# An attention block with a four-layer feed-forward branch on 8 cores: first two token blocks through V's weights together, weights in halves of whole rows, w3 read from a 2-byte copy, stores of K and Q issued by ScalarE

## The chip, the cores and the metric

The kernel runs on all 8 cores of one Trainium2 chip. The time of a run is the device time of its slowest core, in microseconds. Each core works alone on its own half of one of four sequences (2048 tokens of its own, and the 2048 others of the same sequence for keys and values); no data passes between cores. Engines are named as in the profile: PE is TensorE, DVE is VectorE, ACT is ScalarE, POOL is GpSimd, SP is SyncE. Each issues its instructions in program order.

## The reference

The input is normalised (layer norm over 1024 channels), and two branches are added to it:

```
xn = layernorm(x)                                  # x: 4 x 4096 x 1024
x + attn(xn) + ffn(xn)

attn: q, k: 32 heads of 32 channels; v: 16 heads of 64
      aw = softmax(q k^T);  aw = aw[first half] - lam * aw[second half]   (16 pairs)
      a = aw v;  a = a * rsqrt(mean(a*a) + 1e-5) * g * (1 - LAMBDA_INIT);  out a @ Wo.T
ffn:  h = silu(xn w1.T * s1) * (xn w2.T * s2)      # 1024 -> 4096
      h = gelu(h h1.T * s);  h = gelu(h h2.T * s)  # 4096 -> 4096, twice
      out h w3.T * s                               # 4096 -> 1024
```

## The kernel before

The program of a core has three stages.

**Projections.** The 4096 tokens are cut in 32 tiles of 128 (`xt`, a ring of four buffers) and 8 blocks of 512 tokens (four tiles each); blocks 0 to 3 are the core's own. A tile is loaded by SP (`load_x`), its mean and variance are taken on DVE (`stats_dve`, L1354 to L1357), `rstd_act` on ACT makes the reciprocal deviation (L1232, L1234), `norm_dve` writes the normalised tile `xnb` in bf16 (L1366), `turn_pe` transposes it on PE (L997), and `turn_act` copies it out of PSUM to the block (L1243). Load `j` waits until tile `j - 4` has been normalised. Every block is multiplied by V's and K's weights, the first four by Q's too: 8 groups of 8 matmuls for each of V, K and Q, each group into one of four PSUM banks `ppj` (L1163). DVE copies V groups to the staging buffer `stg` (L1397), ACT the K and Q groups (L1263); for K and Q, DVE squares the copy (L1406) and PE sums the squares (`stat_pe`, L1010). A finished `stg` is stored to DRAM scratch by SP (V at L941, K and Q at L956, two DMAs). The order of the groups and the places at which the next tile is turned (`turn_after`) are the same on every engine: block 0 is V, K, Q; each later one K, Q, V. DVE and ACT do in one go, at such a place for tile `t`: the normalising of tile `t+1`, the statistics of tile `t+2`, and for ACT the reciprocal deviation of `t+2` and the copy of tile `t`. They wait there in program order if the tile isn't in.

The weights are float32 in DRAM and bf16 in SBUF, so POOL issues their loads (the DMA converts, queue q0). Those of V lie in `wbuf[0]` and `wbuf[1]`, K's in `wbuf[2]` and `wbuf[3]`, Q's in `bufX`. Each of the tensors of V and K is two pieces of 128 x 4096 (four of the eight groups of 128 input channels each), and each piece comes in two DMAs of half the output channels: `by_half` cuts 512 of each 1024 columns, so that a row is four runs of 512 elements, 2048 bytes read and 1024 written. The first V group waits for both first halves (`s_wv`), the third for the second ones.

**Gate.** 32 output tiles of w1 and w2 (`pM`, L1205), multiplied by silu on ACT and DVE. Their weights come as 16 transfers `w12m` of 1 MiB in SBUF, through the five buffers `wbuf` used as a ring. Three quarters of the result go to DRAM scratch `a_s`.

**Attention and feed-forward.** A planner (class `Plan`) writes out beforehand one fixed order for each engine, in which the attention's matmuls (`psM`, `psL`, `psR` L1105, `psV` L1122) stand between those of the feed-forward branch (`psF`: h1 and h2 at L1037, w3 at L1047), chunk by chunk of 512 tokens, four in all. A feed-forward weight transfer is one ring buffer `wbuf`: 128 x 4096, 2 MiB of float32 read and 1 MiB of bf16 written, issued by POOL (L841) when the buffer that it takes is free (`fetch_wait`). For h1 and h2 one buffer serves one group of 32 matmuls. For w3 a "slab" serves 8 matmuls of each of four groups, and a group of w3 needs four slabs one after the other: the first four slabs (output half 0) become free during the last of their four groups, eight matmuls apart, and the next group needs the slabs of output half 1 at the same pace.

## Time and profile before

| | us |
|---|---|
| median of 3 runs (lowest, highest) | 3927.49 (3921.65, 4089.25) |
| the profiled execution, its own time | 3930.18 |
| its span on the slowest core (core 4) | 3928.6 |
| spans of the 8 cores | 3893.5 to 3928.6 |
| projections, gate, rest, on core 4 | to about 369, to about 820, to the end |

PE is busy 97% of the span and carries most of the chain that ended last. Where it is busy it mostly works on matmuls of 512 columns, which follow one another; so what can be read from the profile is mainly where PE stands still or runs at the lower clock, and what it then waits for. All rows are of core 4.

### The profile page before, as it was taken

The numbers are of one execution on the slowest core, as the hardware profiler recorded it, in microseconds if no ns is written. First come the engines' busy times: TensorE is split into PE (matmuls) and PEld (weight loads), VectorE is DVE, ScalarE is ACT, GpSimd is POOL, SyncE is SP. The second block draws the span as 40 slices with busy tenths as digits, with TensorE's granted clock in tenths as the row PEclk, the third lists the DMA queues.
The fourth block names the chain that finished last, engine by engine and source line by source line (L and its number), as shares of the span: only waits on it lengthen the run. The fifth ranks groups of instructions, "written<-read, shape, count | busy, mean of one in ns | idle before, by whom it ended". The sixth has DMA issues, their size and how long they took to land.

```text
span 3928.6 us, 62214 instructions; the slowest of 8 cores (3893.5 to 3928.6 us)
## 1 busy us (share of the span) xinstructions
PE 3807.9 (97%) x21634; PEld 1522.9 (39%) x21634; DVE 2798.8 (71%) x1912; ACT 2706.0 (69%) x2687; POOL 177.4 (5%) x343
## 2 busy tenths in 40 slices
PE   5999999999999999999999999999999889999998
PEld 2444444433333333333333333333333333333333
DVE  3444111168888888887888887888888878888882
ACT  2332111158888887788888876888888768888880
POOL 1000000000000000000000000000000000000000
PEclk9999999999999999999999999999999999999999
DMA  8445423266766667786666678666666767666666
GB/s 157 108 119 110 103 61 71 61 126 127 129 131 126 128 129 164 162 158 132 126 128 130 124 172 182 127 135 130 127 128 132 165 146 151 130 129 125 132 120 153
DMA packets 167356, 510.10 MB, mean 130 GB/s; under 512 B 15344, under 2 KB 70640, under 8 KB 127120
## 3 DMA queue, kind: packets, MB, share of 16 engines
q0 software_dynamic: 51328, 333.60, 49.0%
q1 hardware_dynamic: 115728, 172.53, 15.1%
q8 instruction: 185, 3.03, 0.3%
q14 instruction: 115, 0.94, 0.1%
HBM read 789.19 MB, written 50.33 MB: 214 GB/s over the span
## 4 chain that ended last, share of the span: by engine, by line
PE 90%; DMA 7%; issue 1%; ACT 1%; DVE 1%; POOL 0%; SPq 0%; ACTq 0%; DVEq 0%; POOLq 0%
PE psF L1037 45%; PE psV L1122 11%; PE pM L1205 11%; PE psM L1105 8%; PE ppj L1163 6%; PE psF L1047 5%; DMA wb<-w3m 2%; DMA wb<-h1m 1%; PE psF L1064 1%; DMA xt<-x 1%; PE psF L1076 1%; DMA vb<-v_scr 1%; DMA wb<-wvm 1%; DMA kb<-k_scr 1%; ACT e L1306 1%
## 5 line engine op out<-in xcount | busy, mean ns | idle before, releaser
L1484 DVE TENSOR_TENSOR acc<-acc,e 128x2048 f32<-128x2048 f32 x832 | 1904.7, 2289 | 139.4 <-ACT e L1311 84.3
L1306 ACT ACTIVATE e<-psM,biasb 128x1536 bf16<-128x1536 f32 x1024 | 1576.7, 1540 | 456.7 <-PE psL L1105 235.4
L1037 PE MATMUL psF<-xn_own,wb 128*128 128x512 bf16 x4096 | 975.0, 381 | 12.1 <-DMA wb<-h1m 12.1
L1037 PE MATMUL psF<-bufX,wb 128*128 128x512 bf16 x4096 | 970.3, 381 | 7.3 <-DMA wb<-h1m 7.3
L1037 PEld LDWEIGHTS psF<-xn_own,wb 128*128 128x128 bf16 x4096 | 362.2, 98 | 502.5 <-issue 134.3
L1037 PEld LDWEIGHTS psF<-bufX,wb 128*128 128x128 bf16 x4096 | 363.8, 98 | 496.6 <-issue 124.9
L1122 PE MATMUL psV<-e,vb 128*64 128x512 bf16 x4096 | 496.1, 385 | 2.1 <-DMA vb<-v_scr 2.0
L1205 PE MATMUL pM<-xn_own,wb 128*128 128x512 bf16 x2048 | 442.3, 379 | 1.0 <-DVE stg L1397 0.6
L1105 PE MATMUL psM<-qb,kb 32*128 32x512 bf16 x3072 | 402.6, 386 | 15.7 <-ACT e L1306 7.4
L1311 ACT ACTIVATE e<-psR,biasb 128x512 bf16<-128x512 f32 x512 | 348.4, 680 | 0.1
L1311 ACT ACTIVATE e<-psL,biasb 128x512 bf16<-128x512 f32 x512 | 348.2, 680 | 0.1
L1280 ACT ACTIVATE t0b<-pM,scl 128x1024 f32<-128x1024 f32 x64 | 71.3, 1114 | 359.6 <-PE pM L1205 359.6
L1122 PEld LDWEIGHTS psV<-e,vb 128*64 128x64 bf16 x4096 | 212.2, 110 | 262.8 <-issue 107.7
L1205 PEld LDWEIGHTS pM<-xn_own,wb 128*128 128x128 bf16 x2048 | 200.2, 98 | 242.8 <-issue 1.6
L1520 DVE TENSOR_SCALAR gst<-psF,scl 128x512 f32<-128x512 f32 x256 | 191.4, 747 | 135.0 <-PE psF L1037 133.1
L1105 PEld LDWEIGHTS psM<-qb,kb 32*128 32x128 bf16 x3072 | 100.1, 91 | 448.6 <-issue 448.6
L1105 PE MATMUL psL<-qb,kb 32*128 32x512 bf16 x512 | 198.1, 387 | 0.0
L1105 PE MATMUL psR<-qb,kb 32*128 32x512 bf16 x512 | 198.1, 387 | 0.0
L1482 DVE TENSOR_TENSOR acc<-e 128x2048 f32<-128x2048 bf16 x64 | 146.5, 2289 | 46.8 <-ACT e L1311 46.2
L1449 DVE SCALAR_TENSOR_TENSOR astg<-pM,scl,t0b 128x1024 bf16<-128x1024 f32 x32 | 41.1, 1283 | 174.6 <-PE pM L1205 172.4
L1488 DVE TENSOR_TENSOR accb<-acc,e 128x2048 bf16<-128x2048 f32 x64 | 146.5, 2289 | 13.9 <-ACT e L1311 7.3
L1452 DVE SCALAR_TENSOR_TENSOR bufX<-pM,scl,t0b 128x512 bf16<-128x512 f32 x32 | 24.0, 751 | 174.8 <-PE pM L1205 174.8
(106 smaller groups left out, 2164.1 us busy)
## 6 DMA issues: line engine op xcount, KB each, us to landing
wb<-h1m POOLq DMA_DIRECT2D x128, 1024.0 KB, 9.4
wb<-h2m POOLq DMA_DIRECT2D x128, 1024.0 KB, 8.6
kb<-k_scr SPq DMA_DIRECT2D x128, 256.0 KB, 4.9
vb<-v_scr SPq DMA_DIRECT2D x128, 256.0 KB, 5.4
wb<-w3m POOLq DMA_DIRECT2D x32, 1024.0 KB, 10.4
xt<-x SPq DMA_DIRECT2D x32, 512.0 KB, 7.7
wb<-w12m POOLq DMA_DIRECT2D x16, 1024.0 KB, 9.0
a_scr<-astg SPq DMA_DIRECT2D x32, 384.0 KB, 8.2
```

Of the source, the lines that this page charges most:

```text
L1037: t = pe.matmul(pf, wbuf[slot][:, 128 * n:128 * (n + 1)], src_of(kind, c)[:, 512 * n:512 * (n + 1)], start=(n == 0), stop=(n == 31))
L1047: t = pe.matmul(pf, src_of(kind, c)[:, 512 * n + 128 * tt:512 * n + 128 * (tt + 1)], wbuf[slot][:, 512 * (n % 8):512 * (n % 8 + 1)], start ...
L1105: t = pe.matmul(ps, kb[32 * k:32 * (k + 1), o:o + 128], qb[32 * k:32 * (k + 1), :], start=True, stop=True, tile_position=(32 * k, 0))
L1122: t = pe.matmul(psV[64 * m:64 * (m + 1), :], vb[:, o:o + 64], ee[:, e0:e0 + 512], start=(j == 0 and par == 0), stop=(j == PU - 1 and par = ...
L1163: t = pe.matmul(pp, lhs, rhs, start=(ic == 0), stop=(ic == 7))
L1205: t = pe.matmul(pp[:, 512 * cc:512 * (cc + 1)], wbuf[slot][:, o:o + 128], xn_own[:, x0:x0 + 512], start=(ic == 0), stop=(ic == 7))
L1306: act.activation(eb[i % NE][:, 0:1536], psM, AF.Exp, bias=biasb[:, h:h + 1]).then_inc(s_exp, 1)
L1311: act.activation(eb[i % NE][:, 1536:2048], psR if i % 2 == 0 else psL, AF.Exp, bias=biasb[:, h:h + 1]).then_inc(s_exp, 1)
L1482: dve.tensor_add(acc, eb[(i - 1) % NE], ee).then_inc(s_add, 1)
L1484: dve.tensor_add(acc, acc, ee).then_inc(s_add, 1)
L1488: dve.tensor_add(accb, acc, ee).then_inc(s_add, 1)
L1520: dve.tensor_scalar(gst[m % 3][:, o:o + 512], pf, ssc[:, a:a + 1], None, OP.mult).then_inc(s_evict, 1)
```

## The change

Five things are changed; the planner and the order of the third stage are as before.

1. The projections are cut into 7 phases instead of 8 blocks. Phase 0 holds blocks 0 and 1: V of block 0, V of block 1, then K and Q of block 0, K and Q of block 1. Later phases are the blocks 2 to 7 as before. In phase 0 the tiles of block 1 are turned after groups 1, 3, 5 and 7, those of block 2 after 15, 24, 33 and 42.
2. Weights of Q, K and V are laid out by output half: `wbuf[0]` holds all 1024 input channels of V's first 512 outputs, and so on. Each is one DMA of 128 whole rows, 16384 bytes read and 8192 written, and a group waits for one of them.
3. POOL copies w3 once, during the gate stage, from float32 to a bf16 tensor `w3_b` in DRAM: eight DMAs, one after each of the w12 loads 4 to 11. The w3 slabs are then loaded from it.
4. The loads of the slabs wait for those eight copies.
5. The stores of K and Q are issued by ACT right after its last copy of the eight, instead of by SP.

```diff
@@ build
-    wq_d = D("wqm", [128, 8192], F32, kind="ExternalInput").ap()
+    wq_d = D("wqm", [2, 128, 4096], F32, kind="ExternalInput").ap()
+    w3_b = D("w3_b", [8, 128, 4096], BF16, kind="Internal").ap()
...
+    def phase_groups(ph):
+
+        if ph == 0:
+            v0, kq0 = block_groups(0)
+            v1, kq1 = block_groups(1)
+            return v0 + v1 + kq0 + kq1
+        v, kq = block_groups(ph + 1)
+        return kq + v
...
-    def turn_after(b, n):
-        every = len(proj_groups(b)) // 4
+    def turn_after(ph, n):
+        if ph == 0:
+            return n in (1, 3, 5, 7, 15, 24, 33, 42)
+        every = len(phases[ph]) // 4
         return n % every == every // 2 - 1
...
@@ fetch_src
-            return w3_d[4 * key[2] + key[3]]
+            return w3_b[4 * key[2] + key[3]]
@@ gpsimd_program
-        for src, first, early in ((wv_d, 0, s_wv), (wk_d, 2, s_wk)):
-            for half in range(2):
-                for n in range(2):
-                    pool.dma_start(by_half(wbuf[first + n], 4, half), by_half(src[n], 4, half)).then_inc(
-                        early if half == 0 else s_w[first + n], 16)
+        for n in range(4):
+            src = wv_d[n] if n < 2 else wk_d[n - 2]
+            pool.dma_start(wbuf[n], src).then_inc(s_w[n], 16)
         for half in range(2):
-            pool.dma_start(by_half(bufX[:, 0:8192], 8, half), by_half(wq_d, 8, half)).then_inc(
-                s_wq[half], 16)
+            pool.dma_start(bufX[:, 4096 * half:4096 * (half + 1)], wq_d[half]).then_inc(s_wq[half], 16)
...
             pool.dma_start(wbuf[slot], w12_d[k]).then_inc(s_w[slot], 16)
+            if 4 <= k < 12:
+                pool.dma_start(w3_b[k - 4], w3_d[k - 4]).then_inc(s_w3b, 16)
         for k, (key, _) in enumerate(plan.fetch):
             fetch_wait(pool, 20 + k)
+            if key[0] == "s":
+                pool.wait_ge(s_w3b, 128)
@@ scalar_program
                     act.activation(stg[slot][:, 512 * a:512 * (a + 1)], ppj[i % 4], AF.Copy,
                                    scale=QK_SCALE).then_inc(s_kqcopy, 1)
+                    if i + 1 == end_of[(b, kind)]:
+                        act.wait_ge(s_kqcopy, n_kqcopy[i + 1])
+                        for e in range(2):
...
+                            act.dma_start(dst, part).then_inc(s_stg[slot], 16)
```

The two places on which most of the argument rests, as the engines' instructions stand. First SP at the start of the program, where the tile loads (`xt`) and the stores of V (`v_scr`) and K (`k_scr`) stand in one row. Before:

```order
L851 DMA xt<-x 128x1024 x8
L941 DMA v_scr<-stg 128x16x256
L851 DMA xt<-x 128x1024 x2
L956 DMA k_scr<-stg 64x8x512 x2
L851 DMA xt<-x 128x1024
```

And now:

```order
L859 DMA xt<-x 128x1024 x10
L949 DMA v_scr<-stg 128x16x256
L859 DMA xt<-x 128x1024
L949 DMA v_scr<-stg 128x16x256
L859 DMA xt<-x 128x1024 x8
```

Ten tile loads instead of eight stand ahead of the first store of V, the second store of V comes one load later, and no store of K or Q stands between the loads.

Second DVE at the same place, from the end of the opening piece (statistics of tile 5, in `xt1`) on: `CAST` is the copy of a V group, `BN_STATS` the statistics of a tile, `TENSOR_SCALAR xnb` its normalising. Before:

```order
L1357 BN_AGGR lnst1<-lnst1 128x2
L1397 CAST stg0<-ppj0 128x8x64
L1397 CAST stg0<-ppj1 128x8x64
L1397 CAST stg0<-ppj2 128x8x64
L1366 TENSOR_SCALAR xnb2<-xt1,lnst1 128x1024
L1354 BN_STATS lnst2<-xt2 128x6
L1355 BN_STATS lnst2<-xt2 128x6
L1357 BN_AGGR lnst2<-lnst2 128x2
L1397 CAST stg0<-ppj3 128x8x64
L1397 CAST stg0<-ppj0 128x8x64
```

And now:

```order
L1398 CAST stg0<-ppj1 128x8x64
L1367 TENSOR_SCALAR xnb2<-xt1,lnst1 128x1024
L1355 BN_STATS lnst2<-xt2 128x6
L1356 BN_STATS lnst2<-xt2 128x6
L1358 BN_AGGR lnst2<-lnst2 128x2
L1398 CAST stg0<-ppj2 128x8x64
L1398 CAST stg0<-ppj3 128x8x64
L1367 TENSOR_SCALAR xnb0<-xt2,lnst2 128x1024
L1355 BN_STATS lnst3<-xt3 128x6
L1356 BN_STATS lnst3<-xt3 128x6
```

The statistics of tiles 6, 7, 8 and 9 now stand after two copies each, among the first eight copies, where before only those of tile 6 did; copy of group 4 stands behind tile 7, of group 6 behind tile 8, of group 8 behind tile 9.

## Rows read from the trace of the kernel before

**Rows 1.** The page: busy time and share of the span of each engine.

```profile
PE 3807.9 (97%) x21634; PEld 1522.9 (39%) x21634; DVE 2798.8 (71%) x1912; ACT 2706.0 (69%) x2687; POOL 177.4 (5%) x343
```

**Rows 2.** Windows of first stage: length, busy PE, PEld, DVE, ACT, POOL, clock, DMA share, GB/s.

```profile
0.00:27.00 27.00, 4.05 (x32) 3.10 (x32) 12.92 (x23) 6.51 (x14) 13.00 (x32) 1.00 0.95 206
...
69.50:84.50 15.00, 0.15 (x2) 0.10 (x1) 2.11 (x5) 2.75 (x6) 0.00 (x0) 0.66 0.24 65
84.50:148.60 64.10, 62.81 (x308) 28.55 (x308) 27.58 (x56) 19.43 (x38) 0.00 (x0) 0.97 0.41 107
148.60:370.00 221.40, 218.51 (x1122) 102.08 (x1120) 103.10 (x195) 63.55 (x120) 0.97 (x2) 1.00 0.41 108
```

**Rows 3.** Waits of PE over the whole span: total us, times, longest.

```profile
PE psF L1047 <- DMA wb<-w3m: 29.0, 10, 5.6
PE psF L1037 <- DMA wb<-h1m: 19.3, 3, 7.3
```

**Rows 4.** Timeline of the start, several engines: start, us, instruction, idle before and its releaser.

```profile
19.48 1.01 PE L997 MATMUL ptr<-identb,xnb 128*128 128x128 bf16 x8 [2.17 <-DVE xnb L1366]
21.76 0.69 DVE L1354 BATCH_NORM_STATS2 lnst<-xt 128x6 f32<-128x512 f32 x1 [2.54 <-DMA xt<-x]
...
27.57 6.45 PE L1163 MATMUL ppj<-wb,xn_own 128*128 128x512 bf16 x16 [7.08 <-DMA wb<-wvm]
...
36.36 3.23 PE L1163 MATMUL ppj<-wb,xn_own 128*128 128x512 bf16 x8 [2.35 <-DMA wb<-wvm]
...
50.34 15.48 SPq L851 DMA_DIRECT2D xt<-x  x2
...
79.97 0.69 DVE L1354 BATCH_NORM_STATS2 lnst<-xt 128x6 f32<-128x512 f32 x1 [14.69 <-DMA xt<-x]
...
83.72 1.36 SPq L956 DMA_DIRECT2D k_scr<-stg  x2
...
84.39 0.59 PE L1010 MATMUL pstat<-sqb,band 128*128 128x512 bf16 x1 [14.85 <-DVE sqb L1406]
```

**Rows 5.** DMA queues from 32 to 48 us: packets, MB, share of 16 engines.

```profile
q0 software_dynamic: 2288, 2.28, 111.6%
```

**Rows 6.** DMA queues from 1580 to 1605 us, h1 and wo loads beside K and V loads.

```profile
q0 software_dynamic: 519, 3.86, 89.7%
q1 hardware_dynamic: 519, 0.94, 11.8%
```

**Rows 7.** DMA queues from 1485 to 1490 us, loads of 4096-byte packets alone.

```profile
q1 hardware_dynamic: 466, 1.70, 100.9%
```

**Rows 8.** DMA queues from 370 to 820 us, the gate stage.

```profile
q0 software_dynamic: 2846, 20.83, 27.8%
```

**Rows 9.** POOL's issues of w3 slabs at the first chunk's end.

```profile
1504.65 0.53 POOL L841 DMA_DIRECT2D wb<-w3m  x1 [32.45 <-PE psF L1047]
1506.81 0.53 POOL L841 DMA_DIRECT2D wb<-w3m  x1 [1.63 <-PE psF L1047]
1510.82 0.53 POOL L841 DMA_DIRECT2D wb<-w3m  x1 [3.48 <-PE psF L1047]
```

**Rows 10.** Timeline of PE at the first chunk's end.

```profile
1516.24 0.38 PE L1047 MATMUL psF<-wb,bufX 128*128 128x512 bf16 x1 [1.09 <-DMA wb<-w3m]
...
1523.58 3.15 PE L1047 MATMUL psF<-wb,bufX 128*128 128x512 bf16 x7 [5.02 <-DMA wb<-w3m]
```

**Rows 11.** Windows of PE at the four chunk ends: length, busy, clock, DMA share, GB/s.

```profile
1521.00:1535.00 14.00, 10.05 (x36) 0.52 1.00 189
2300.00:2314.00 14.00, 8.05 (x38) 0.76 1.03 157
3088.00:3106.00 18.00, 13.16 (x62) 0.72 0.97 202
3865.00:3890.00 25.00, 15.95 (x58) 0.73 0.88 181
```

**Rows 12.** Waits of PE at the last chunk's end, 3830 to 3929 us.

```profile
PE psF L1047 <- DMA wb<-w3m: 9.1, 3, 3.7
```

More of the change, by code:

```diff
@@ L625, in proj_groups @@
         q = [("q", g, 0) for g in range(8)] if b < 4 else []
-        return v + k + q if b == 0 else k + q + v
-    proj = [(b, n, *g) for b in range(8) for n, g in enumerate(proj_groups(b))]
+        return [(b, *x) for x in v], [(b, *x) for x in k + q]
+    def phase_groups(ph):
[5 more added lines that the diff above has]
+        return kq + v
+    NPH = 7
+    phases = [phase_groups(ph) for ph in range(NPH)]
+    proj = [g for ph in range(NPH) for g in phases[ph]]
     NPROJ = len(proj)
     def count(kinds, upto):
-        return sum(p[2] in kinds for p in proj[:upto])
+        return sum(p[1] in kinds for p in proj[:upto])
     n_vcopy = [count("v", i) for i in range(NPROJ + 1)]
@@ L670, in stat_order, with kq_index @@
         return out
-    stat_at = [stat_order(b) for b in range(8)]
-    proj_at = [sum(len(proj_groups(k)) for k in range(b)) for b in range(8)]
-    kq_at = [n_kqcopy[proj_at[b]] for b in range(8)]
-    def kq_index(b, n):
-        return n_kqcopy[proj_at[b] + n]
+    stat_at = [stat_order(gs) for gs in phases]
+    proj_at = [sum(len(gs) for gs in phases[:ph]) for ph in range(NPH)]
+    def kq_index(ph, n):
+        return n_kqcopy[proj_at[ph] + n]
     def ring(k, of):
@@ L932, in sync_program @@
             turned += 1
-        for b in range(8):
-            for n, (kind, a, dh) in enumerate(proj_groups(b)):
-                i = proj_at[b] + n + 1
+        for ph in range(NPH):
+            for n, (b, kind, a, dh) in enumerate(phases[ph]):
+                i = proj_at[ph] + n + 1
                 if i == end_of[(b, kind)]:
@@ L943, in sync_program @@
                                          s_stg[slot], 16)
-                    else:
-                        sp.wait_ge(s_kqcopy, n_kqcopy[i])
-                        for e in range(2):
-                            src = stg[slot][64 * e:64 * (e + 1), :].rearrange(
-                                "p (g t) -> p g t", g=8)
-                            if kind == "k":
-                                dst = k_s.rearrange("(g e) p t -> e p g t", e=2)[e][
-                                    64 * (b % 2):64 * (b % 2 + 1), :,
-                                    512 * (b // 2):512 * (b // 2 + 1)]
-                            else:
-                                dst = q_s.rearrange("(g e) p t -> e p g t", e=2)[e][
-                                    :, :, 512 * b:512 * (b + 1)]
-                            sp.dma_start(dst, src).then_inc(s_stg[slot], 16)
-                if turn_after(b, n) and turned < 32:
+                if turn_after(ph, n) and turned < 32:
                     load_x(sp, turned + 3)
@@ L1013, in build @@
     max_no, stat_no = {}, {}
-    for b in range(8):
-        for now in stat_at[b]:
+    for ph in range(NPH):
+        for now in stat_at[ph]:
             for n in now:
-                kind, g, _ = proj_groups(b)[n]
-                stat_no[(b, n)] = len(stat_no) + 1
+                b, kind, g, _ = phases[ph][n]
+                stat_no[(ph, n)] = len(stat_no) + 1
                 if g == 7:
@@ L1130, in tensor_program @@
         turned = 4
-        for b in range(8):
-            blk = block(b).rearrange("p (c t) -> p c t", c=8)
-            for n, (kind, a, dh) in enumerate(proj_groups(b)):
-                i = proj_at[b] + n
+        for ph in range(NPH):
+            for n, (b, kind, a, dh) in enumerate(phases[ph]):
+                blk = block(b).rearrange("p (c t) -> p c t", c=8)
+                i = proj_at[ph] + n
                 pp = ppj[i % 4]
@@ L1253, in scalar_program @@
         turned = 4
-        for b in range(8):
-            for n, (kind, a, dh) in enumerate(proj_groups(b)):
-                i = proj_at[b] + n
+        for ph in range(NPH):
+            for n, (b, kind, a, dh) in enumerate(phases[ph]):
+                i = proj_at[ph] + n
                 if kind != "v":
@@ L1385, in vector_program @@
         turned = 4
-        for b in range(8):
-            last = len(proj_groups(b)) - 1
-            for n, (kind, a, dh) in enumerate(proj_groups(b)):
-                i = proj_at[b] + n
+        for ph in range(NPH):
+            last = len(phases[ph]) - 1
+            for n, (b, kind, a, dh) in enumerate(phases[ph]):
+                i = proj_at[ph] + n
                 st = stage_of[(b, kind)]
```

97 lines of the change are left out of this document (47 added, 50 removed).

## The prediction

> **What bounds the kernel now.** The page first: PE is busy 97% of the span [rows 1], 3807.9 of 3928.6 us, DVE 71%, ACT 69%. So a change can give back only the 121 us in which PE stands, and what it loses where its clock is low. The waits of PE come next [rows 3]: 29.0 us for w3 slabs and 19.3 us for h1 weights; the rest of what matters lies at the start [rows 4]: 7.1 and 2.35 us for V's weights and 14.85 us in the middle of Q's groups. The last is put down to DVE's squares, but those wait for ACT, and ACT and DVE stand in order behind the statistics of tile 8, whose load landed at 79.97 us, 29.6 us after its issue at 50.34. That load was issued right behind the store of V. The windows show the same: 15 us almost without PE from 69.5, then 64.1 us until 148.6, when block 1 ends [rows 2]. Fourth, the ends of the four chunks [rows 9 to 12]: w3 slabs issued 2 to 4 us apart, PE waiting for them, and the clock granted at 0.52 to 0.76 on average right there, 1.2 instead of 2.4 GHz for a part of the stretch, each time after PE had stood.
>
> **Prices of a packet.** Shares of 16 engines times 16 times the stretch, over the packets, give the engine time of one. Weights in 1024-byte packets (2048 read): 1.116 x 16 x 16 / 2288 = 0.125 us [rows 5]. Weights in 8192-byte packets (16384 read): 0.897 x 16 x 25 / 519 = 0.691 us, and the K and V packets beside them (2048 bytes) 0.118 x 16 x 25 / 519 = 0.091 us [rows 6]. Float32 packets of 4096 bytes without conversion: 1.009 x 16 x 5 / 466 = 0.173 us [rows 7]. Per byte read the last two are equal (16384 / 0.691 = 23.7 kB a us, 4096 / 0.173 = 23.7), per byte written they are not (11.9 against 23.7). I conclude that the reading sets the price, and that an 8192-byte packet without conversion costs 2 x 0.173 = 0.346 us. Second, rows 6 have 519 packets of each queue although they are so different in length: with both queues full, an engine takes one packet of each in turn.
>
> The Trainium skill ("DMA: Bandwidth & Descriptors", section "Where 436 GB/s comes from") names as one ceiling the ports through which bytes enter SBUF. Were that the bound here, the bytes written would set the time, and a slab from the 2-byte copy would take as long as now; the rows above speak against it, and it is the second rival below.
>
> **V's weights and the start.** Whole rows: the 6 MiB of V, K and Q are 768 packets of 0.691 us instead of 6144 of 0.125: 33 instead of 48 us of the 16 engines. They start at about 8 us as before. But in turn with these long packets a tile of x (8 packets an engine) takes 8 x (0.691 + 0.173) = 6.9 us as long as weights are streaming, and so does each weight DMA. I follow both:
> - Tile 3 is under way when the weights begin and is in by about 16; tile 4 by 23, 5 by 30, 6 by 37, 7 by 44, 8 by 51, 9 by 58, at which time the weights (six pieces and one of w12, 7 x 6.9 = 48 us) are in too. V's halves land at about 16 and 23, K's at 30 and 37, Q's at 44 and 51: all before they are wanted.
> - PE can begin when tile 3 is turned, which was at 19.48 to 20.5 [rows 4]; it began at 27.57. I take 20.5, so 7 us are won at once. The first three groups take 3.2 us each as now (6.45 us for two, 3.23 for one [rows 4]).
> - Then it is DVE's order that counts. Copy of group 2 stands behind the statistics of tile 6 (37 + 1.4 us), copy of group 4 behind tile 7, copy of group 6 behind tile 8, copy of group 8 behind tile 9. A group may start when the one four before it is copied: group 6 at 39, group 8 at 48, group 10 at 53, group 12 at 60. Four more groups bring V of both blocks to its end at 67.
> - 32 groups of K and Q follow. From 148.6 to 370 us there are 112 groups in 221.4 us [rows 2], 1.98 us each with their sums of squares and turns: 63 us. Phase 0 ends at 130.5 where block 1 ended at 148.6: 18 us. For low clock after the short stands in front of groups 6 to 12 and for small waits like those in the stretch to 148.6 (1.3 us) I take off 3: **15 us won**. Bounds: if the tiles come as fast as in the run before (tile 4 in at 21.76 [rows 4]) no DVE wait is left, V ends at about 56 and 28 us are won. If V's store delays tile 10 as it did tile 8, by up to 14.85 us, nothing is won.
>
> Tiles 8 and 9 now are ahead of V's store in SP's row; tile 10 is behind it and is wanted only at group 15, when the weight queue is empty. SP's second load at 50.34, which took with the first 15.48 us to issue, has no counterpart.
>
> **Stores of K and Q on ACT.** 12 pairs, 1.36 us of issue each on SP [rows 4], so 16 us more on ACT, which is busy 63.55 of 221.4 us there [rows 2]. Behind an issue on ACT stand its next copy and tile copies; PE needs a copied bank only three groups later, 5.9 us. Nothing on the path. For SP it takes away waits that in the first stage cost PE nothing after 148.6 (2.9 us idle of 221.4 [rows 2]): at most those 3 us. I take 0.
>
> **The copy of w3.** Eight DMAs, 2 MiB read each, at the price above 8 x 5.5 = 44 us of 450 in a stage where the weight queue is used 27.8% [rows 8], and PE's list of waits names no w12 load. They stand behind w12 loads that were issued well ahead; the next w12 load waits behind a copy at most 6 us, with some 28 us between loads. If that cover were gone it would be 8 x 5.5 = 44 us. I take 0. The new wait ahead of the first slab is met some 700 us earlier.
>
> **The w3 slabs.** A slab takes 8 x (0.691 + 0.091) = 6.3 us now, and 8 x (0.346 + 0.091) = 3.5 us from the copy. Three follow one another at a chunk's end [rows 9], so they land 2.8, 5.6 and 8.4 us earlier. At the first end the first and second were late by 1.09 and 5.02 us [rows 10]: both gone. The second and third ends wait together with the first 29.0 - 9.1 = 19.9 us [rows 3, 12], on average 3.3 a slab for two slabs: gone. At the last end no attention stands between the matmuls, and PE wants a slab every 1.7 us (8 matmuls; 1122, short transposes among them, took 218.51 us [rows 2], 0.195 each): it waited 9.1; the first wait falls from 3.7 to 0.9, and the next two are 3.5 - 1.7 = 1.8 each. 4.5 us stay. The clock: low time is twice (1 - clock) times the window [rows 11]: 13.4, 6.7, 10.1 and 13.5 us, 43.7 in all, of which PE stood a part. If it stood there all its 23.8 us of the windows, half of the rest was lost, 10 us; if none, 22. The standing lies mostly ahead of the fall, I take 15. Sum: 29.0 + 15 - 4.5 - 1.5 (clock that stays) = 38, and with a little h1 slab wait left behind, **38 us won**. Bounds 20 (half of the slabs still late) and 51 (29 + 22). What is late next is the h1 weights after them, 19.3 us [rows 3]; they are triggered by the last slabs' release, move along with PE, and are not shortened.
>
> **The sum.** 3930.18 - 15 - 38 = 3877 against the profiled execution's own time. That one is 2.7 us above the median of the three; **3875 us** is predicted. What a measurement of this kernel can tell from no change is about 2%, 79 us; 53 us is less.
>
> **Rivals.**
> 1. *More than the sum:* the start wins its 28, and shorter slabs also relieve the loads of h1, K and V behind them (19.3 us for h1, with its clock some 12 more). For it: the queue moves less just before these. Against: at these places it streams h1 and wo, which are converted as before. 28 + 44 + 25: 3833 us, over 2% faster.
> 2. *The slab's time doesn't fall,* since bytes written count, or latency. Rows 10 to 12 stay as they are; only the start wins: 3915 us. Against it: the prices per byte above.
> 3. *Slower: ACT is held by its own stores.* SP was held 14.5 us in issuing one tile load behind V's store, while packets stood in its queue [rows 4]. If each of the 12 pairs holds ACT that long, PE stands 14.5 - 5.9 = 8.6 us each, 103 us, less the 53: 3927 + 50 = 3977 us or so. It makes the kernel slower from 5.9 + 53 / 12 = 10.3 us a pair on. Against it: at 83.72 two K stores took 1.36 us with the queue empty, and ACT's queue will hold only its own stores, a pair every 16 us or more.
> 4. *The start gives nothing* (tile 10 late): 3890 us.
>
> **Chances.** The forecast 0.62, rival 1 0.10, rival 2 0.11, rival 3 0.03, rival 4 0.14. From the bounds: the forecast alone reaches from 3852 to 3900. The range 3845 to 3905 holds it and rival 4, and leaves out rivals 1, 2 and 3 with what they are worth, some 0.22. Faster by over 2% (below 3849) 0.10, within 2% 0.88, slower by over 2% 0.02.
>
> **What would show it.** In the changed profile: first V group at 20 to 21 us; DVE waiting for `xt` four times between 30 and 58 us, some 5 us each; no stand of 15 us about 70; phase 0 over at about 131 and the gate begun at about 354 instead of 369. ACT's K and Q stores under 2 us a pair. PE's waits for `w3_b` slabs at most 6 us in total, nearly all at the last chunk's end, its waits for h1 about 19. The clock at the first three ends at 1.0. The prediction is wrong if tiles keep coming every 4 us while weights stream (start wins more), if w3 slabs still land 16 us after issue, or if h1's waits grow by what w3's lose, the stall being handed on.

## The result, and the profile after

| | before | after |
|---|---|---|
| median, us (lowest, highest) of 42 runs each | 3939.82 (3921.65, 4615.01) | 3913.01 (3905.44, 4592.92) |
| ratio after to before | | 0.9958, 95% interval 0.9946 to 0.9971 |
| span of the profiled execution, slowest core | 3928.6 | 3911.2 (core 3) |

The ratio is worth 16 us (0.0042 x 3927.5), where 53 were forecast, and 3913 us lies outside the range of 3845 to 3905. Both columns, and the medians of some experiments below, contain runs with a lower clock on one die; the ratios leave these out, and all comparisons here go by them and by the profiled executions.

The page of the changed kernel, to be held against [rows 1]: busy time of the engines, then the group of the gate's matmuls in its list of the costliest groups, which names the idle time before them last.

```profile
PE 3794.9 (97%) x21634; PEld 1520.5 (39%) x21634; DVE 2797.8 (72%) x1912; ACT 2705.7 (69%) x2687; POOL 176.5 (5%) x347
...
L1193 PE MATMUL pM<-xn_own,wb 128*128 128x512 bf16 x2048 | 445.2, 381 | 26.8 <-DVE astg L1450 25.4
```

PE still stands 116 us. The waits of PE, in total, number and longest, against [rows 3]:

```profile
PE ptr L992 <- DVE xnb L1367: 33.8, 8, 10.3
PE pM L1193 <- DVE astg L1450: 25.4, 1, 25.4
PE psF L1032 <- DMA wb<-h1m: 17.3, 4, 8.0
...
PE psF L1042 <- DMA wb<-w_b: 1.4, 3, 0.9
```

The wait for w3 slabs (now from `w_b`) is down from 29.0 to 1.4 us. In its place stands one wait that was nowhere before: PE waits once, 25.4 us, in the middle of the gate stage, for DVE's write to the staging buffer `astg`. Windows of the changed kernel, with the columns of [rows 2], show the stages on core 3:

```profile
20.00:67.50 47.50, 29.53 (x136) 13.54 (x136) 19.19 (x34) 8.46 (x18) 0.00 (x0) 0.89 1.00 209
...
370.00:820.00 450.00, 424.16 (x1954) 191.56 (x1953) 82.97 (x98) 69.55 (x64) 11.64 (x22) 0.97 0.53 93
```

From 20 to 67.5 us PE works 29.5 of 47.5 us. In the gate stage it loses 25.8 of 450 us, and its clock is 0.97 on average. So that one core doesn't decide, here are the same marks as means over the 8 cores, from the first and last matmul of each stage, and the sums of PE's waits and of its time at the low clock (1.2 GHz):

| us, mean of 8 cores | before | after | after - before | forecast |
|---|---|---|---|---|
| gate stage begins | 369.6 | 364.3 | -5.3 | -15 |
| length of the gate stage | 442.7 | 467.4 | +24.7 | 0 |
| length of the third stage | 3090.2 | 3059.5 | -30.7 | -38 |
| waits for w3 slabs | 25.8 | 1.4 | -24.4 | -24.5 |
| waits for h1 weights | 12.3 | 14.1 | +1.8 | 0 |
| low clock: projections, gate, third stage | 16.2, 0, 56.9 | 10.7, 23.0, 29.7 | | |

**The gate stage** is read from four views. The chain of work that ended last in the changed kernel, from 366 us (start, us, what):

```profile
366.12 57.46 another core or an unknown queue
...
428.75 20.78 DMA a_scr<-astg
...
451.05 69.08 PE pM L1193 x307
```

What the profile can't name for 57.46 us is shown by SP's own instructions (start, us, instruction):

```profile
365.68 0.38 SPq L949 DMA_DIRECT2D v_scr<-stg  x1
423.69 0.51 SPq L882 DMA_DIRECT2D qb<-q_scr  x1
...
428.75 78.86 SPq L965 DMA_DIRECT2D a_scr<-astg  x8
```

SP issues the last store of V at 365.68 and then stands in `wait_scratch`, the wait for all stores of the projections, before it loads Q, K and V for the attention. Only behind these loads, in SP's row, come the stores `a_scr` of the gate's result. `astg` has three slots; DVE's fourth output tile needs the first slot stored. DVE waited for it 39.7 us, PE's four banks were full, PE stood. The store of V took 57.9 us to land after the change and 30.6 before (issues of 355 to 430 us: form, number, KB, median us from issue to landing; after, then before):

```profile
v_scr<-stg SPq DMA_DIRECT2D x1, 1024.0 KB, 57.9
```

```profile
v_scr<-stg SPq DMA_DIRECT2D x1, 1024.0 KB, 30.6
```

Why it took so long is in POOL's issues of the changed kernel:

```profile
365.00 2.13 POOL L841 DMA_DIRECT2D wb<-w12m  x4 [353.76 <-PE ppj L1152]
367.08 0.55 POOL L843 DMA_DIRECT2D w_b<-w3m  x1
395.10 0.56 POOL L841 DMA_DIRECT2D wb<-w12m  x1 [27.47 <-PE pM L1193]
395.65 0.51 POOL L843 DMA_DIRECT2D w_b<-w3m  x1
```

Four w12 loads take 4 x 8 x 0.69 = 22 us of the queue, and with the packets of the store between them they kept it busy until about 395. Now a copy stands behind them, and when it ends the next load and the next copy are there. The queues in two stretches, before (395 to 400), then after (395 to 400, 405 to 410, 420 to 424 us): packets, MB, share of 16 engines.

```profile
q1 hardware_dynamic: 1564, 0.79, 53.1%
q0 software_dynamic: 44, 0.23, 24.5%
```

```profile
q0 software_dynamic: 20, 0.57, 103.1%
q1 hardware_dynamic: 18, 0.01, 0.9%
...
q0 software_dynamic: 96, 0.83, 105.0%
q1 hardware_dynamic: 96, 0.05, 4.7%
...
q1 hardware_dynamic: 1057, 0.53, 44.2%
```

The store is 2048 packets of 512 bytes on q1. While q0 has work the numbers of both queues are equal (20 and 18, 96 and 96): one packet of each in turn, so the store gets on at q0's pace. Before, a gap in q0 let 1564 of them through in 5 us; after, the gap came some 23 us later. From 395 to 400 us q0's packets are nearly all of the copy (0.57 MB in 20), and on average one costs 1.031 x 16 x 5 / 20 = 4.1 us, six times a weight packet.

The Trainium skill ("DMA: Bandwidth & Descriptors", section "Queues, rings and completion order") says that an engine goes round its queues and takes a packet from each; the equal counts agree.

**The start.** DVE's waits for a tile of x in the changed kernel, and PE's groups of V (to be held against [rows 4]):

```profile
22.76 0.69 DVE L1355 BATCH_NORM_STATS2 lnst<-xt 128x6 f32<-128x512 f32 x1 [5.54 <-DMA xt<-x]
```

```profile
26.28 1.01 PE L992 MATMUL ptr<-identb,xnb 128*128 128x128 bf16 x8 [7.80 <-DVE xnb L1367]
27.09 4.95 PE L1152 MATMUL ppj<-wb,xn_own 128*128 128x512 bf16 x16
...
69.05 7.07 PE L1152 MATMUL ppj<-wb,xn_own 128*128 128x512 bf16 x32 [2.64 <-DVE stg L1398]
```

DVE waits at 22.76, 29.85, 37.86, 45.87, 53.63, 58.89 and 66.51 us, a tile every 7 to 8 us while weights stream. The one at 22.76 is tile 3, the next ones are tiles 4 to 9. PE begins V at 27.09, hardly earlier than before (27.57), and ends V of both blocks at 76. What was won is the short middle: the stand of 14.85 us near 84 us is gone. By the means over the cores the first 48 groups of the stage were done at 140.0 us instead of 147.1, and of these 7 us 5.3 were left when the gate stage began.

**The ends of the chunks.** Windows at or near the places of [rows 11], the first, third and fourth end, with the columns of [rows 2]:

```profile
1516.00:1536.00 20.00, 20.00 (x125) 7.61 (x124) 18.96 (x13) 17.26 (x17) 1.58 (x3) 1.00 0.39 114
...
3088.00:3106.00 18.00, 16.34 (x90) 5.88 (x89) 17.41 (x11) 14.52 (x16) 1.58 (x3) 0.91 0.84 267
3860.00:3885.00 25.00, 24.12 (x118) 10.37 (x117) 7.70 (x11) 3.23 (x4) 0.53 (x1) 1.00 0.65 209
```

At the first and the last end PE hardly stands any more and its clock is 1.00, where it had been 0.52 and 0.73. At the third end it still stands 1.7 us, and the clock is 0.91, where it had been 0.72. A slab landed 6.4 us after issue (median of 32), before 10.4. Queue q0 from 3860 to 3866 us, while slabs come from the copy (packets, MB, share of 16 engines):

```profile
q0 software_dynamic: 329, 2.41, 96.4%
```

That is 0.964 x 16 x 6 / 329 = 0.28 us a packet; 0.346 was forecast, and with conversion it was 0.691.

### The profile page after: what moved, and what is told of

It reads as the page before. It is cut to its first block, busy times and chain, and to the rows that moved or that the text cites. A ratio compares the mean times of both kernels' runs of the same rounds, so it can differ in the third digit from the quotient of the medians.

```text
span 3911.2 us, 62248 instructions; the slowest of 8 cores (3885.0 to 3911.2 us)
## 1 busy us (share of the span) xinstructions
PE 3794.9 (97%) x21634; PEld 1520.5 (39%) x21634; DVE 2797.8 (72%) x1912; ACT 2705.7 (69%) x2687; POOL 176.5 (5%) x347
## 4 chain that ended last, share of the span: by engine, by line
PE 88%; DMA 5%; DVE 3%; issue 2%; another core or an unknown queue 1%; ACT 1%; SPq 0%; DVEq 0%; ACTq 0%; POOLq 0%
PE psF L1032 46%; PE psV L1117 11%; PE pM L1193 10%; PE psM L1100 8%; PE ppj L1152 6%; PE psF L1042 4%; DVE acc L1485 2%; DMA wb<-h1m 1%; DMA xt<-x 1%; PE psF L1059 1%; PE psF L1071 1%; DMA vb<-v_scr 1%; DMA kb<-k_scr 1%; DMA a_scr<-astg 1%
## 5 line engine op out<-in xcount | busy, mean ns | idle before, releaser
L1032 PEld LDWEIGHTS psF<-bufX,wb 128*128 128x128 bf16 x4096 | 363.6, 98 | 497.8 <-issue 125.8
L1193 PE MATMUL pM<-xn_own,wb 128*128 128x512 bf16 x2048 | 445.2, 381 | 26.8 <-DVE astg L1450 25.4
L1100 PE MATMUL psM<-qb,kb 32*128 32x512 bf16 x3072 | 401.1, 385 | 15.8 <-ACT e L1307 8.7
## 6 DMA issues: line engine op xcount, KB each, us to landing
wb<-w12m POOLq DMA_DIRECT2D x16, 1024.0 KB, 11.3
```

The source lines that it names most:

```text
L1032: t = pe.matmul(pf, wbuf[slot][:, 128 * n:128 * (n + 1)], src_of(kind, c)[:, 512 * n:512 * (n + 1)], start=(n == 0), stop=(n == 31))
L1100: t = pe.matmul(ps, kb[32 * k:32 * (k + 1), o:o + 128], qb[32 * k:32 * (k + 1), :], start=True, stop=True, tile_position=(32 * k, 0))
L1193: t = pe.matmul(pp[:, 512 * cc:512 * (cc + 1)], wbuf[slot][:, o:o + 128], xn_own[:, x0:x0 + 512], start=(ic == 0), stop=(ic == 7))
```

## The experiments

All ratios are to the kernel before, measured beside it on the same chip. The experiments ran on three chips, on which the kernel before took 3932.5, 3928.2 and 3925.4 us (medians of the times that the ratio uses), so times of different chips are compared by their ratios. The stage marks are means over 8 cores of one execution, as above. Edits are against the changed kernel unless said otherwise.

### Copies later

```diff
-            if 4 <= k < 12:
-                pool.dma_start(w3_b[k - 4], w3_d[k - 4]).then_inc(s_w3b, 16)
+            if k >= 8:
+                pool.dma_start(w3_b[k - 8], w3_d[k - 8]).then_inc(s_w3b, 16)
```

> The changed kernel with one edit: the eight copies of w3 stand behind the w12 loads 8 to 15 instead of 4 to 11. Theory: the changed kernel lost what it had won because SP stands in wait_scratch until V's last store has landed (57.9 us after issue instead of 30.6), since the first two copies fill the gap in the weight queue in which that store used to drain; SP's first a_scr store is then late, and DVE and PE stand 25 us. Then with late copies V's last store lands about 30 us after issue, PE's 25 us wait for astg is gone, the gate stage takes 443 to 446 us, and the kernel 3885 us (25 less than the changed one). Rival: the copies cost engine time of the DMA wherever they stand (32768-byte packets of 4.5 us ahead of the a_scr stores); then the wait comes back later in the stage and the kernel takes 3900 to 3911 us.

Measured: 3891.57 us (median of 5), ratio 0.9894 (0.9880 to 0.9908), 25 us better than with the early copies (0.0064 x 3927.5). The gate stage is 442.7 us long on all cores, PE's wait for `astg` and the low clock there are gone, and V's store landed 30.4 us after issue.

This is what the theory said. The eight copies are all still made. What they cost in the changed kernel is where they stood, not that they are made.

### No copy at all

```diff
-            return w3_b[4 * key[2] + key[3]]
+            return w3_d[4 * key[2] + key[3]]
...
-            if 4 <= k < 12:
-                pool.dma_start(w3_b[k - 4], w3_d[k - 4]).then_inc(s_w3b, 16)
...
-            if key[0] == "s":
-                pool.wait_ge(s_w3b, 128)
```

> The changed kernel without the copy of w3; slabs come from the float32 w3 as before. What is left is the new start, the new weight layout and ACT's stores. Theory: the gate stage is back at 443 us, the waits for w3 (23 to 29 us a core) and the low clock at the chunk ends are back, and the kernel takes some 3922 us, 5 us under the kernel before: that is what the first stage is worth. The difference to the run with late copies is what the 2-byte slabs are worth: 32 to 40 us. Rival: the slabs are worth less than 20 us, and the third stage became shorter for another reason (then this kernel takes 3905 or less).

Measured: 3914.68 us (6 runs), ratio 0.9947 (0.9929 to 0.9966); gate begins at 365.2, gate stage 442.7, third stage 3082.3. PE's waits for w3 and h1 on its slowest core:

```profile
PE psF L1038 <- DMA wb<-w3m: 26.6, 8, 6.5
PE psF L1028 <- DMA wb<-h1m: 14.6, 4, 5.3
```

Both numbers of the theory missed: it had 3922 us, and 32 to 40 us for the slabs. Against the kernel with late copies, on the same chip, the ratio is 21 us worse, and the third stage is 16.1 us longer. This can be added up: w3 waits +21.7, half of 13.0 us more at low clock +6.5, h1 waits -6.1, V loads (`psV`) -3.6, `accb` -2.7; sum 15.8. So some 12 of the 28 us won at the slabs are given back at the next loads, for which PE now arrives sooner.

One thing stays unexplained. This kernel's third stage has the same instructions in the same order as that of the kernel before, and is yet 8 us shorter (3082.3 against 3090.2). The traces show where: PE spent 11.1 us less at the low clock (45.8 against 56.9) and waited 1.5 us less for w3 and 2.1 for h1. Why, they don't show. So by its ratio this kernel, with the new start and no copy, is 21 us faster than the kernel before, though its gate stage begins only 4.4 us sooner.

### SP free of the wait

Copies stay early; SP's wait for the stores and its six loads move to the 17th output tile of the gate, behind the first stores of `a_scr`.

```diff
-        wait_scratch(sp)
-        load_q(sp, 0)
...
         for ot in range(32):
+            if ot == 16:
+                wait_scratch(sp)
+                load_q(sp, 0)
...
```

> The changed kernel with the copies where they are, but SP's wait for the scratch stores and its first six loads of Q, K and V stand behind the sixteenth a_scr store instead of ahead of the first. Theory (SP held in order): the first a_scr stores are issued when their tile is done, so PE's wait of 25 us falls to at most 8 (the stores still stand behind V's store in SP's queue, which empties at about 423 us); 3886 to 3895 us. Rival (the DMA engines themselves are too busy with the copies): the wait stays 20 us or more, 3905 to 3915 us.

Measured: 3892.27 us (5 runs), ratio 0.9895 (0.9881 to 0.9909), the same as with late copies. V's store took 58.7 us to land, as long as in the changed kernel, and SP's row no longer stands behind it (SP's issues):

```profile
367.16 0.38 SPq L949 DMA_DIRECT2D v_scr<-stg  x1
383.81 112.74 SPq L966 DMA_DIRECT2D a_scr<-astg  x9
```

The gate stage is 442.7 to 444.6 us. A late store alone costs next to nothing; what costs is the row of instructions behind its wait.

### Copies in shorter packets

Each copy as two DMAs of half rows: packets of 4096 bytes written instead of 32768, 256 of them a copy instead of 32.

```diff
-                pool.dma_start(w3_b[k - 4], w3_d[k - 4]).then_inc(s_w3b, 16)
+                for h in range(2):
+                    pool.dma_start(w3_b[k - 4][:, 2048 * h:2048 * (h + 1)],
+                                   w3_d[k - 4][:, 2048 * h:2048 * (h + 1)]).then_inc(s_w3b, 16)
```

> The changed kernel with each copy of w3 cut in two DMAs of half rows: packets of 4096 bytes written instead of 32768, sixteen an engine and copy instead of two, the same bytes and the same places. Theory (no gap in the weight queue before V's store is through): packets of the store get more turns, but the queue stays full until about 415 us; V's store still lands 45 us or more after issue, PE waits 15 to 25 us, 3900 to 3911 us. Rival (it is the length of the 32768-byte packets that holds the store): it lands in 35 us or less, PE's wait falls under 8 us, 3885 to 3893 us.

Measured: ratio 0.9955 (0.9939 to 0.9971), as the changed kernel (7 runs, the lowest 3912.95 us). V's store landed after 58.1 us, and PE waited as before on its slowest core:

```profile
PE pM L1195 <- DVE astg L1452: 23.8, 1, 23.8
```

So it is not the length of single packets but that q0 has no gap. The counts agree. The store has 2048 / 16 = 128 packets an engine. Four w12 loads, two copies and one more w12 load have 32 + 32 + 8 = 72 an engine when the copies are in short packets and 32 + 4 + 8 = 44 when they are in long ones: too few turns either way. With short packets 1168 of the store's packets, 73 an engine, had gone by 421 us, and the rest went in the gap behind.

### V's, K's and Q's weights in short packets

Against the kernel with late copies: each of the six loads as four DMAs of 1024 columns.

```diff
+        for n in range(6):
...
+            for c in range(4):
+                last = s_w[n] if n < 4 else s_wq[n - 4]
+                pool.dma_start(dst[:, 1024 * c:1024 * (c + 1)],
+                               src[:, 1024 * c:1024 * (c + 1)]).then_inc(
+                                   last if c == 3 else s_wp[n], 16)
```

> The kernel with late copies; besides, each of the six loads of V's, K's and Q's weights is four DMAs of 1024 columns: packets of 2048 bytes written instead of 8192, the same bytes. Theory (an engine takes one packet of each queue in turn, so long weight packets hold up the tiles of x): tiles land every 3 to 4 us instead of every 7 to 8 while weights stream, PE waits for the turned tiles (ptr, 33 us in the late-copy run) 15 us or less, the gate stage begins about 355 us instead of 365, and the kernel takes 3880 us. Rival (the tiles are held by the bytes that all queues share, or by the chain of normalising): tiles come as before, nothing changes, 3892 us.

Measured: ratio 0.9931 (0.9909 to 0.9953) against the 0.9894 (0.9880 to 0.9908) it started from. It rests on five times that spread from 3889.2 to 3910.3 us, so no loss is shown, and no gain either. The gate stage begins at 372.6 us as a mean of 8 cores, but on two of them the granted clock was 0.81 from 44 to 204 us, except near 80 us, where every core's fell to 0.5 (windows from 90 to 200 us of core 7, then of core 5):

```profile
90.00:200.00 110.00, 109.09 (x452) 46.87 (x451) 35.20 (x74) 32.92 (x61) 0.00 (x0) 0.81 0.29 76
```

```profile
90.00:200.00 110.00, 107.47 (x539) 49.39 (x537) 43.89 (x90) 35.41 (x66) 0.00 (x0) 1.00 0.38 100
```

Cores 6 and 7 began the gate stage at 386.4 and 384.8 us, the other six at 366.9 to 369.6, on average 368.2; that is still 3 us later than with long packets, not 10 sooner as the theory had it. The tiles come early, and the standing moves elsewhere (PE, then DVE, then SP, on core 7; core 1 has the same waits, 8.47 and 12.68 us, and an issue of 18.88):

```profile
21.69 5.08 PE L1159 MATMUL ppj<-wb,xn_own 128*128 128x512 bf16 x16 [1.42 <-DMA wb<-wvm]
...
35.66 4.92 PE L1159 MATMUL ppj<-wb,xn_own 128*128 128x512 bf16 x16 [8.44 <-DMA wb<-wvm]
```

```profile
76.14 0.69 DVE L1362 BATCH_NORM_STATS2 lnst<-xt 128x6 f32<-128x512 f32 x1 [8.06 <-DMA xt<-x]
```

```profile
50.10 0.38 SPq L953 DMA_DIRECT2D v_scr<-stg  x1
50.58 17.80 SPq L863 DMA_DIRECT2D xt<-x  x1
```

PE begins V at 21.7 instead of 27.1, then waits 8.4 us for V's second half. V ends sooner, so V's store is issued while weights still stream, and the tile load behind it takes SP 17.80 us to issue: what happened to the kernel before [rows 4] comes back.

### K and Q stored by SP again

Against the kernel with late copies; the twelve pairs of stores go back to SP.

```diff
+                    else:
+                        sp.wait_ge(s_kqcopy, n_kqcopy[i])
...
+                            sp.dma_start(dst, src).then_inc(s_stg[slot], 16)
...
-                            act.dma_start(dst, part).then_inc(s_stg[slot], 16)
```

> The kernel with late copies and the stores of K and Q issued by SP again, in between its tile loads, as before the change. Theory: ACT's issuing of them costs and gives nothing; 3892 us, the gate stage begins within 1 us of the late-copy run (365.5). Rival (SP's row was what the change had to relieve): tile loads wait behind the stores, the gate stage begins 3 us or more later, 3895 us or more.

Measured: ratio 0.9905 (0.9889 to 0.9920) against 0.9894 (0.9880 to 0.9908); gate begins at 363.6 against 365.5. No difference can be told: no gain or loss of this part is shown, as forecast.

### K's weights held back, long and short packets

POOL waits for tile 5 to be normalised ahead of K's weights; once against the kernel with late copies, once against the one with short packets (where the loop variable runs to 6).

```diff
         for n in range(4):
+            if n == 2:
+                pool.wait_ge(s_norm, 6)
```

> The kernel with late copies; besides, POOL waits until tile 5 is normalised (about 40 us) before it issues K's and Q's weights. Whole rows stay. Theory (turn by turn): tiles 3 to 5 still come every 7 to 8 us beside V's two halves, the next ones fast; PE's waits for turned tiles fall from 33 to about 20 us; but K's halves land at 50 to 60 us, wanted from 65 on, so the gate stage begins 5 to 8 us earlier: 3885 us. Rival (the tiles would have come no faster alone): no change in them and K's weights late, 3892 to 3900 us.

> Both edits of the two runs before: short packets and POOL's wait ahead of K's and Q's weights. Theory: tiles 3 to 5 fast because of short packets, the rest because the queue is empty; V of both blocks ends near 60 us instead of 76, gate from 350 to 355 us, 3878 us. Rival (after the tiles are fast the weights are late): K's groups wait for weights and it is no faster than short packets alone.

Measured: 0.9909 (0.9895 to 0.9923) and 0.9912 (0.9896 to 0.9928); gate begins at 367.1 and 368.8, where the theories had 357 to 360 and 350 to 355. With long packets the waits for a turned tile fall from 34.0 to 21.6 us, PE runs through V until 58 us. Then DVE waits 18.37 us for a tile at 78.23, and PE stands in K:

```profile
82.69 0.58 PE L1007 MATMUL pstat<-sqb,band 128*128 128x512 bf16 x1 [18.73 <-DVE sqb L1409]
```

The same standing with another name: whoever finishes V before the weights are in meets V's store and the tile load behind it.

### V stored by ACT

Against the kernel with short packets, and (second) against the kernel with late copies: ACT issues the stores of V, so that no tile load stands behind them.

```diff
+                if kind == "v" and i + 1 == end_of[(b, kind)]:
+                    slot, _ = ring(stage_of[(b, kind)], 3)
+                    act.wait_ge(s_vcopy, n_vcopy[i + 1])
+                    act.dma_start(v_s[:, :, 256 * b:256 * (b + 1)].rearrange("h p c -> p h c"),
+                                  stg[slot].rearrange("p (h c) -> p h c", h=16)).then_inc(
+                                      s_stg[slot], 16)
```

> The kernel with late copies and short weight packets; besides, the stores of V are issued by ACT as those of K and Q are, so that SP's queue holds only tile loads. In the short-packet run the tiles up to 9 came fast, but the next one landed only at 76 us, behind V's store in SP's queue. Theory (V's store of 2048 packets of 512 bytes takes its turns beside the weights and holds up the tile behind it): no PE stand of 7 us at 80 us, the gate stage begins at 352 to 358 us instead of 369, the kernel takes 3880 us. Rival (what bounds the start is the bytes of weights, tiles and stores together): the gate stage begins at 363 us or later, 3890 us.

> The kernel with late copies (long weight packets) and V's stores issued by ACT. Theory: with long packets the tiles themselves come late, one every 7 to 8 us, and the store stands behind tile 9 anyway, so this changes the start by 2 us or less: gate stage from 364 us, 3890 us. Rival (V's store is the main brake with either packet length): gate stage begins 5 us or more earlier, 3885 us.

Measured: short packets 3888.11 us, 0.9903 (0.9888 to 0.9918), gate begins at 362.8, some 5 us sooner than with SP's stores (368.2 above) and later than the theory's 352 to 358. Long packets 0.9904 (0.9887 to 0.9920), gate begins at 362.4, three sooner. The ratios don't tell them from the kernel with late copies. With short packets DVE waits for no tile from 25 us on, but ACT now meets the full queue itself (its timeline, slowest core), and PE stands 7.71 us at 78.58 behind ACT's copies of K:

```profile
68.91 8.20 ACTq L1272 DMA_DIRECT2D v_scr<-stg  x1
77.20 1.58 ACT L1250 ACTIVATE stg<-ppj 128x512 bf16<-128x512 f32 x3 [7.34 <-issue]
```

### wo from a 2-byte copy too

Against the kernel with short packets and V stored by ACT: `wo` is copied beside w12 loads 6 and 7, and its eight loads read the copy.

```diff
+    wo_b = D("wo_b", [2, 128, 4096], BF16, kind="Internal").ap()
...
-        return wo_d[key[2]]
+        return wo_b[key[2]]
...
+            if k in (6, 7):
+                pool.dma_start(wo_b[k - 6], wo_d[k - 6]).then_inc(s_w3b, 16)
...
-                pool.wait_ge(s_w3b, 128)
+                pool.wait_ge(s_w3b, 160)
```

> The run before it in this list, and wo too is read from a 2-byte copy made in the gate stage (two more copies, after the w12 loads 6 and 7). With the 2-byte w3 slabs the waits for h1 rose from 10 to 16 us and those for V's attention loads from 0.6 to 4 us a core; these h1 loads are issued right behind wo loads. Theory (a queue of converting loads): the wo loads take half the time, the waits for h1 fall to 8 us or less, V's to 2, and the kernel gains some 12 us against the run before it. Rival (h1's waits come from its own loads): h1 stays at 13 to 16, no gain beyond 3 us.

Measured: **3877.72 us** (3875.70 the lowest of 5), ratio **0.9873** (0.9853 to 0.9893), the best of all kernels here. The interval of the ratio just meets that of the kernel without this copy, but on the same chip the two stand well apart: three times of 3875.7 to 3877.7 us against four of 3886.7 to 3889.5. The third stage falls from 3064.1 to 3054.2 us, mean waits for h1 from 15.3 to 8.1, the time at the low clock there from 33.5 to 23.1. That is the theory's gain of some 12 us; only V's waits stayed (3.4 and 3.6). PE's waits, without and with this copy:

```profile
PE psF L1028 <- DMA wb<-h1m: 14.2, 3, 6.7
...
PE psF L1055 <- DMA wb<-wom: 1.9, 1, 1.9
```

```profile
PE psF L1031 <- DMA wb<-h1m: 9.9, 4, 4.7
```

The h1 loads themselves are as they were. The loads of wo stand among them in POOL's row, and land 10.3 us after issue, where those without this copy took 12.5.

### The old start, with late copies

The kernel before, with the copies at `k >= 8` and the slabs read from them, and nothing else of the change.

```diff
+            if k >= 8:
+                pool.dma_start(w3_b[k - 8], w3_d[k - 8]).then_inc(s_w3b, 16)
         for k, (key, _) in enumerate(plan.fetch):
             fetch_wait(pool, 20 + k)
+            if key[0] == "s":
+                pool.wait_ge(s_w3b, 128)
```

> The kernel before the change with one part of it: w3 read from the 2-byte copy, the eight copies after the w12 loads 8 to 15. Old start, old weight layout, stores on SP. Theory (the parts add up): the third stage is shorter by 16 to 25 us, w3's waits fall from 26 to 3 us a core, the rest as before; 3903 to 3910 us. Rival (the 2-byte slabs were worth more without the new start): under 3898 us.

Measured: 3898.8 us (7 runs), ratio 0.9923 (0.9909 to 0.9938), 30 us; gate begins at 369.7, third stage 3064.4 (-25.8), waits for w3 1.6, for h1 16.1 (+3.8), low clock there 33.2 (-23.7). The median of its four times that count for the ratio is 3895.5, below the theory's 3903 to 3910 and near what the rival said: the copy was worth more here (30 us) than with the new start (21). The copy alone brings most of what the whole change could.

## Why the prediction was wrong, step by step

**The copy of w3 ("I take 0"): this step failed, by 25 us.** The reason given was an average, 27.8% use of the weight queue over the gate stage [rows 8], and that PE waits for no w12 load. Both held and neither was the point. The copies were put where the stage is at its fullest: the first stood behind four w12 loads issued at once, and beside the last store of V, which needs a gap in that queue. I had followed POOL's queue, but not SP's, where the wait for that store stands ahead of the stores of `a_scr` on which DVE, and so PE, depends. The sentence that "the next w12 load waits behind a copy at most 6 us" was short by a little and about the wrong wait: the one issued at 395.10 took 18.6 us to land where 10.4 were usual at that place before, 8 more, and PE still waited for none. Also a copy takes an engine two packets of some 4.1 us, 8.2 us, not 5.5. Late copies (-25 us), SP freed (-25 us) and shorter packets (0) show together: no gap in q0, store of V late, SP's row late, `astg` full. Each of the first two takes away one link and brings it all back.

**The start ("15 us won"): a third of it came.** The price of a packet in turn was right: 7 to 8 us a tile against the 6.9 forecast, and DVE waits at 30, 38, 46, 54, 59 and 67 us where 30, 37, 44, 51, 58 were written down. But the slow pace began one tile earlier than I had it. Tile 3, which I had in by 16, came at 22.76, tile 4 at 30 instead of 23, and so on up to tile 9 at 67 instead of 58. So PE's first group came at 27.1 instead of 20.5, V ended at 76 instead of 67, and the gate began at 364 instead of 354. The 32 groups of K and Q then took 66 us (from 74.0 to 140.0, means over the cores), near the 63 that I had for them. The late tile 10 of the fourth rival didn't come: its statistics at 77.55 us waited for nothing. What the start is worth depends on the measure. By the marks it is 4.2 us (365.5 against 369.7 with the old start and the same copies). By the ratios it is 11 us (0.9894 against 0.9923), but those are of two chips, and of these 11 us 7 are the difference of the kernel before on them: the times themselves are 3891.3 and 3895.5, 4.2 us apart. On the chip of the old start the kernel with late copies and V stored by ACT took 3887.7, 7.8 us less, and its gate stage began 7.3 us sooner. In all five attempts at more, the standing moved between the tile, V's second half and V's store, and the gate began at 362.4 to 368.8. One rival is not refuted by them: that the start is bound by the work of the DMA engines as a whole. From 20 to 67.5 us they were 100% busy in the changed kernel (the window above), 94% to 106% in the five attempts, and two of these began the gate within 1 us of the 363 us at which that rival stood.

**The w3 slabs ("38 us won"): waits right, worth less.** The waits fell by 24.4 us, as forecast, and the clock at the first and the last end rose to 1.00. At the third end it was 0.91, where 1.0 was forecast. In the length of the third stage it is 16 us (against no copy) or 26 (old start with copy), by the ratios 21 or 30. Two terms were mis-sized. The clock was put at 15 us; half of the time saved at 1.2 GHz is 6.5 against no copy and 12 with the old start. And "not shortened" for the h1 waits was right only for those loads' length: PE arrives sooner, and h1, V and `accb` take back 12.4 us. The last line of the prediction named this ("the stall being handed on"), the sum did not hold it.

**ACT's stores ("I take 0"): right.** An issue took 1.25 to 1.32 us on ACT for a pair, and putting them back on SP changed nothing. The Trainium skill says the same of issuing engines ("DMA: Bandwidth & Descriptors", section "Issuing engines are not separate DMA queues"): another issuer saves only the time of issuing. The 8.20 us of ACT's store of V shows that the third rival's condition exists, though K's and Q's stores didn't meet it.

**The rivals.** The second, that a slab's time wouldn't fall, is refuted: 6.4 us to landing against 10.4, and 0.28 us a packet against 0.691. The ceiling at the ports that the Trainium skill names ("DMA: Bandwidth & Descriptors", section "Where 436 GB/s comes from") did not bind these loads: as many bytes were written as before, in less time. The first named the relief of the loads behind: small for w3, and real when wo was shortened too (7.2 us of h1 waits, 10 of the stage).

**The sum.** By the means over the cores: -5.3 + 24.7 - 30.7 = -11.3 us, with -16 measured by the ratio. With the copy's place right it would have been some -41 (ratio 0.9894), 3886 us, inside the range, though 12 us short of the 53: the failed step alone took the time out of the range, and the start and the slabs account for the 12.

What stays open: the 8 us by which the third stage of the kernel without copies is shorter than that of the kernel before; how much the new start is worth, 4 to 11 us with the copies and up to 21 by the ratio without them; and whether its order or the DMA engines' work as a whole bounds it.

## What to carry to other kernels

A copy or prefetch "in a free queue" has to be placed by the microsecond of the stage, not by its average use: look for the stores that are draining just then, and for what stands in their issuer's row behind the wait for them. When a wait at PE is removed, charge the gain with what the next loads take back, here 12 of 28 us, and shorten those in the same step if the same trick serves them. Count tiles from the trace, one by one, before building a schedule on the pace between them.

## What the hardware showed that was not expected

- A store of many short packets moves at the pace of the long ones it takes turns with: 2048 packets of 512 bytes landed 30.6 us after issue with one gap in the weight queue, 57.9 us without, though their own engine time is small (1057 packets in 4 us once alone, 44.2% of the engines).
- A converting copy from DRAM to DRAM, 2 MiB read, went as 32 packets of 32768 bytes written, two an engine, of some 4.1 us, where a weight packet of 8192 bytes takes 0.69. Four such weight packets, the same bytes, are 2.8.
- The low clock in the gate stage cost less than its length. It lasted 20 to 27 us on each core (23.0 on average), but most of it lay in the stand itself. From 451 to 478 us, right behind the stand, the granted clock was 0.90, 1.2 instead of 2.4 GHz for 2 x 0.10 x 27 = 5.4 us, and PE did 113 matmuls where it did 127 in the same stretch of the kernel with late copies: 14 x 27 / 127 = 3.0 us. With the mean stand of 22.3 us that is 25.3, and the stage had grown by 24.7.

```profile
451.00:478.00 27.00, 26.95 (x113) 11.70 (x114) 5.20 (x6) 4.45 (x4) 0.00 (x0) 0.90 0.09 30
```

```profile
451.00:478.00 27.00, 27.00 (x127) 12.23 (x126) 5.38 (x6) 4.46 (x4) 1.03 (x2) 1.00 0.30 67
```

The first row is of the changed kernel, the second of the one with late copies; columns as in [rows 2]. At 1.2 GHz only work that is there to be done is lost.
